# Graph attention and int8 feed-forward on one core: preparation and the first two steps rebuilt

## What was changed

- b1 through W2 and b3 through W4 were two sums of three float32 products each on TensorE, with the bias broadcast to 128 columns. Now VectorE (b1) and GpSimd (b3) scale and add the weight chunks, and TensorE adds up the partitions with four one-column products and one 384-wide product.
- W1 and W2 are loaded in chunks of 128 rows, and the products of A run chunk by chunk; x of group 0 is loaded in two halves.
- x of group 2, the bias rows, Wq and adj of group 1 are loaded after the transposes of group 0.
- In step 0 the high products of the first three Y units come before the wait for the low transpose, and the Y weights are made and released in two halves.
- For groups 0 to 2, ScalarE writes xh straight from x, VectorE writes the float32 normalised x into SBUF and the low part in two halves; before, ScalarE (with GpSimd for half of group 0) normalised into SBUF or, for group 2, PSUM, and then copied.

```diff
@@ sync queue
-            load_x(first, 0, 0)
-            load_w(1, W2)
-            load_w(0, W1)
+            for h, loaded in enumerate((x_first, x_loaded[0])):
+                graphs = slice(2 * h, 2 * h + 2)
+                sp.dma_start(x_t[:, 0, graphs], x_dram[0][:, graphs]).then_inc(loaded, 16)
+            for k in range(C):
+                load_rows(1, k, W2, w_loaded[k // 2])
+                load_rows(0, k, W1, w_loaded[k // 2])
             load_x(first, 0, 1)
             load_adj(first, 0, 0)
+            def load_rest():
+                load_x(first, 0, 2)
+                for n, row in enumerate((b3, b4, bias)):
...
+                sp.dma_start(wq_in[:], Wq.rearrange("(c p) m -> p c m", p=P)).then_inc(wq_loaded, 16)
+                load_adj(first, 0, 1)
...
             normalised_t(Step(sp, -1, True), 1, xl_done, xl, xt_lo, xt_lo_in)
+            load_rest()
@@ tensor, prep
-                pe.wait_ge(bwide_ready, 2)
-                summed(take(), D + 1, lambda k: bwide[:, 0, k, :], lambda k: w_in[:, 1, k, :])
-                summed(take(), D, lambda k: bwide[:, 1, k, :], lambda k: w4t[:, k, :])
+                accs = [take() for i in range(C)]
+                for k in range(C):
+                    pe.wait_ge(w_loaded[k // 2], 16 * (4 if k < 2 else 2))
+                    for i in range(C):
+                        mm = pe.matmul(accs[i][:, 0:D + 1], w_in[:, 0, k, P * i:P * (i + 1)], w_in[:, 1, k, :],
+                                       start=(k == 0), stop=(k == C - 1))
...
+                columns()
                 pe.wait_ge(yw_ready, 1)
+            def columns():
+                bank = ps[:, 5, :]
+                pe.wait_ge(c_ready, 1)
+                for j in range(C):
+                    pe.matmul(bank[:, j:j + 1], c_sum[:, P * j:P * (j + 1)], filler[:, 0:1], start=True, stop=True)
+                pe.matmul(bank[:, C:C + 1], filler[:], c_sum[:, D:D + 1], start=True, stop=True).then_inc(prep_pe, 1)
+            def bias_row():
+                pe.wait_ge(b_folded, 2 * C - 1)
+                pe.matmul(ps[:, 6, 0:D], filler[:], b_sum[:], start=True, stop=True).then_inc(prep_pe, 1)
@@ tensor, first_ys
                 pe.wait_ge(xt_hi_in, landed(t, 1))
+                early = []
+                for p, n in enumerate(FIRST[0:3]):
+                    if p == 2:
+                        pe.wait_ge(prep_sb, 1 + 4 * C)
+                    acc, pairs = y_pairs(t, half, n)
+                    lows = [pair for k, pair in enumerate(pairs) if k % 3 == 2]
+                    product(acc, [pair for k, pair in enumerate(pairs) if k % 3 < 2], closes=False)
+                    early.append((n, acc, lows))
+                a_maxima()
                 pe.wait_ge(xt_lo_in, landed(t, 1))
-                for p, n in enumerate(FIRST[0:6]):
...
+                for n, acc, lows in early:
+                    product(acc, lows, opens=False).then_inc(y_ps[n], 1)
+                y_unit(t, half, FIRST[3])
+                bias_row()
+                pe.wait_ge(yw_ready, 2)
+                pe.wait_ge(v_ready, 1)
+                y_unit(t, half, FIRST[4])
+                pe.wait_ge(prep_sb, 2 + 4 * C)
+                y_unit(t, half, FIRST[5])
                 pe.wait_ge(a_ready, 1)
@@ scalar
+            def x_first_high(g):
+                act.wait_ge(nm1_done, g + 1)
+                act.wait_ge(xt_hi_in, landed(Step(act, 0, True), g))
+                for i in range(G):
+                    ins = nc.scalar.activation(xh[:, :, i], x_t[:, g, i].rearrange("p (c m) -> p c m", c=C), ACT.Identity,
+                                               bias=nm1[:, i:i + 1], scale=rs1[:, i:i + 1])
+                    if i == G // 2 - 1:
+                        ins.then_inc(xh_half, 1)
+                ins.then_inc(xh_done, 1)
@@ vector, prep
+                def fold_c(k):
...
+                    if k == 0:
+                        return nc.vector.tensor_scalar(c_sum[:], w_in[:, 1, k, :], bcol[:, 0, k:k + 1], None, ALU.mult)
+                    return nc.vector.scalar_tensor_tensor(c_sum[:], w_in[:, 1, k, :], bcol[:, 0, k:k + 1], c_sum[:],
+                                                          ALU.mult, ALU.add)
...
                 spread(BY_Y, 0, 2 * C).then_inc(max_ready, 1)
+                x_first_norm(0)
...
-                x_low(first, 0, (0, G // 2))
...
-                for i in range(G):
-                    stats1(first, 0, 1, i)
-                means1(first, 1)
+                fold_c(2).then_inc(c_ready, 1)
+                x_first_low(0)
...
+                weights_y_low(0)
                 for i in range(C):
                     dve.wait_ge(prep_sb, 2 + 3 * C + i)
                     greatest(2 * C + i, a32[:, i, 0:D])
...
                 spread(BY_A, 2 * C, 3 * C + 1).then_inc(max_ready, 1)
-                y_low(first, 0, FIRST[0])
+                weights_y_low(1)
...
+                for i in range(G):
+                    stats1(first, 0, 1, i)
+                means1(first, 1)
+                y_low(first, 0, FIRST[0])
+            def x_first_norm(g):
+                dve.wait_ge(nm1_done, g + 1)
+                for i in range(G):
+                    ins = nc.vector.tensor_scalar(x1[:, 1, i], x_t[:, g, i], rs1[:, i:i + 1], nm1[:, i:i + 1],
+                                                  ALU.mult, ALU.add)
+                chain(ins)
@@ vector, steps 0 and 1
             def first_step(t, half):
+                a_low()
                 y_low(t, half, FIRST[1])
                 keeps(t, half)
-                a_low()
                 column_bias()
-                x_low(t, 1, (0, G // 2))
                 y_low(t, half, FIRST[2])
+                x_first_norm(1)
                 y_low(t, half, FIRST[3])
-                for i in range(G):
-                    stats1(t, 0, 2, i)
-                means1(t, 2)
-                prior(t, half)
-                prior_maxima(t)
+                x_first_low(1)
...
@@ gpsimd
             pool.wait_ge(prep_chain, 1)
+            bias_fold()
             coefficients1(Step(pool, 0, True), 0)
-            first_half(Step(pool, 0, True))
             coefficients1(Step(pool, 0, True), 1)
```

More of the change, by code:

```diff
@@ L384, in xn_of @@
         def xn_of(t, ahead):
-            early = t.peeled and t.value + ahead < 2
+            early = t.peeled and t.value + ahead < 3
             return x1[:, 1] if early else xn
@@ L433, in _ @@
                 for k in range(C):
[L434 to L437 removed]
+                    load_rows(n, k, w, loaded[k])
+            for h, loaded in enumerate((x_first, x_loaded[0])):
[4 more added lines that the diff above has]
+                load_rows(0, k, W1, w_loaded[k // 2])
             load_x(first, 0, 1)
             load_adj(first, 0, 0)
[L440 to L445, removed]
+            def load_rest():
+                load_x(first, 0, 2)
+                for n, row in enumerate((b3, b4, bias)):
+                    sp.dma_start(brow[:, n, :], row.rearrange("(a d) -> a d", a=1).to_broadcast([P, D])
+                                 ).then_inc(b_loaded, 16)
+                sp.dma_start(wq_in[:], Wq.rearrange("(c p) m -> p c m", p=P)).then_inc(wq_loaded, 16)
+                load_adj(first, 0, 1)
             def normalised_t(t, half, made, src, dst, into):
                 sp.wait_ge(ident_ready, 1)
[L450 to L451 removed]
                 sp.wait_ge(made, t + 2)
@@ L606, in product, with y_pairs @@
                 return mm
-            def y_unit(t, half, n):
+            def y_pairs(t, half, n):
                 i, second = divmod(n, 2)
@@ L616, in y_unit @@
                               (xt_lo[:, half, k, rows], yw_hi[:, k, cols])]
-                product(y_bank(t, n)[:, 0:hi - lo], pairs).then_inc(y_ps[n], 1)
+                return y_bank(t, n)[:, 0:hi - lo], pairs
+            def y_unit(t, half, n):
+                acc, pairs = y_pairs(t, half, n)
+                product(acc, pairs).then_inc(y_ps[n], 1)
             def q_unit(half, j):
@@ L917, in prep @@
[L917 to L921, removed]
-                                         scale=w_scale[:, BY_Y:BY_Y + 1]).then_inc(yw_hi_ready, 1)
[L923 to L926, removed]
+                act.wait_ge(prep_pe, C + 1)
@@ new lines, in prep @@
+                nc.scalar.activation(w_in[:, 1, :, D], ps[:, C, C:2 * C], ACT.Copy)
+                copy(bcol[:].rearrange("p n c -> p (n c)"))
+                for half in range(2):
+                    for i in range(C):
+                        copy(y32[:, i, D * half:D * (half + 1)])
+                x_first_high(0)
+                act.wait_ge(scale_ready, 1)
+                weights_y(0)
+                for i in range(C):
+                    copy(a32[:, i])
+                copy(c4[:])
@@ L1072, in second_step @@
                 exps_att(t, NOSELF)
+                x_first_high(2)
                 y_high(t, half, 2)
@@ L1230, in stats1 @@
             def stats1(t, quarter, ahead, i):
```

(85 more changed lines are left out.)

120 lines of the change are left out of this document (57 added, 63 removed).

## The program it belongs to

```python
# x (64, 128, 384) f32, adj (64, 128, 128) int32, W1..W4 (384, 384) f32, Wq (384, 384) int8
def gnn(x, adj):
    q, k = x @ W1.T + b1, x @ W2.T + b2
    att = einsum('bnd,bmd->bnm', q, k) / 28.0
    dia = softmax(where(adj == 0, NEG, att)); prior = softmax(where(adj == 0, NEG, 6.0 * adj))
    fusion = softmax(where(adj == 0, NEG, dia * prior))
    g1 = (fusion @ x) @ W3.T + b3
    noself = softmax(where(adj == 1, NEG, att))
    return g1 + (noself @ g1) @ W4.T + b4
def ffn(x):
    x8 = clip(round(x / 0.02), -128, 127).astype(int8)
    return (x8 @ Wq).astype(float32) * 0.0002 + bias
x = x + gnn(layernorm(x), adj)
x = x + ffn(layernorm(x))
```

## Baseline

| | |
|---|---|
| median of three runs | 462.17 us (462.08 to 462.35) |
| the profiled execution | 463.12 us, its span 461.3 us |
| granted TensorE clock | 0.996 |
| TensorE matmul busy | 450.2 us (98%) |
| VectorE busy | 416.3 us (90%) |
| ScalarE busy | 355.2 us (77%) |
| GpSimd busy | 245.6 us (53%) |
| 12 to 24 us: TensorE, VectorE, ScalarE, GpSimd busy | 11.81, 10.38, 7.81, 6.15 us of 12 |
| 24 to 36 us: the same | 10.60, 11.14, 8.94, 7.14 us of 12 |
| statistics of group 1 on VectorE | four operations, 1.92 us, begun at 22.88 us |

### Its profile

The page is one execution under the profiler, slowest core; times in us unless marked ns, Lnnn a source line. Parts: engine busy times, 40 slices in busy tenths (PEclk is TensorE's granted clock), DMA queues, the critical chain, the costliest instruction groups (busy, mean ns, idle before and its releaser), DMA issues.

```text
span 461.3 us, 9618 instructions
## 1 busy us (share of the span) xinstructions
PE 450.2 (98%) x3074; PEld 273.1 (59%) x3074; DVE 416.3 (90%) x1027; ACT 355.2 (77%) x877; POOL 245.6 (53%) x411
## 2 busy tenths in 40 slices
PE   9989999999999999999999999999999999999985
PEld 7555565565656565565656565565656566565652
DVE  2898898999999999999999999999999999788994
ACT  4666959697896969698796969698796969758852
POOL 0548358463847466463747455363647456435370
PEclk9999999999999999999999999999999999999998
DMA  8926356577795969789796978789696967543145
GB/s 267 284 49 200 87 138 126 118 179 150 173 186 144 198 173 194 108 194 145 162 188 144 200 174 162 131 191 160 153 188 154 206 161 120 108 70 58 24 70 171
DMA packets 140774, 70.45 MB, mean 153 GB/s; under 512 B 107050, under 2 KB 140723, under 8 KB 140723
## 3 DMA queue, kind: packets, MB, share of 16 engines
q1 hardware_dynamic: 133312, 58.82, 56.3%
q0 software_dynamic: 7392, 11.01, 15.6%
q10 hardware_dynamic: 18, 0.00, 0.0%
HBM read 19.88 MB, written 23.59 MB: 94 GB/s over the span
## 4 chain that ended last, share of the span: by engine, by line
PE 72%; DVE 12%; ACT 4%; issue 4%; POOL 3%; DMA 2%; SPq 1%; POOLq 0%; DVEq 0%; ACTq 0%
PE ps L605 72%; DVE y_lo L1360 1%; DVE q_lo L1384 1%; ACT ex L961 1%; DVE st L1235 1%; SPq L454 1%; DMA y<-y 1%; DVE f L1464 1%; DVE xl L1253 1%; DMA xt_lo<-xl 1%; ACT w_in L1025 1%; POOL w_in L1865 1%; POOL rs L1841 1%; DVE x L1373 1%; ACT ps L985 1%
## 5 line engine op out<-in xcount | busy, mean ns | idle before, releaser
L605 PE MATMUL ps<-yw_hi,xt_hi 128*128 128x385 f16 (+1 forms) x384 | 125.2, 326 | 1.5 <-DMA xt_lo<-xl 1.5
L605 PE MATMUL ps<-yw_hi,xt_lo 128*128 128x385 f16 (+1 forms) x384 | 125.0, 325 | 0.0
L605 PE MATMUL ps<-yw_lo,xt_hi 128*128 128x385 f16 (+1 forms) x384 | 124.9, 325 | 0.0
L961 ACT ACTIVATE ex<-masked,ebias,k_att 128x128 f32<-128x128 f32 x188 | 90.2, 482 | 9.6 <-POOL ebias L1907 5.6
L1360 DVE TENSOR_TENSOR y_lo<-ps,y_hi 128x385 f16<-128x385 f32 (+1 forms) x128 | 67.1, 546 | 5.3 <-ACT y_hi L956 3.6
L956 ACT ACTIVATE y_hi<-ps 128x385 f16<-128x385 f32 (+1 forms) x128 | 57.8, 480 | 9.1 <-PE ps L605 9.1
L1838 POOL TENSOR_SCALAR ve<-mv 128x4 f32<-128x4 f32 x31 | 17.2, 556 | 84.4 <-DVE mv L1245 76.5
L1994 POOL TENSOR_TENSOR x_t<-x_t,b 128x384 f32<-128x384 f32 x64 | 62.0, 1004 | 0.0
L1003 ACT ACTIVATE q_hi<-ps,c_s 128x512 f16<-128x512 f32 x48 | 32.8, 686 | 35.0 <-PE ps L605 35.0
L605 PE MATMUL ps<-xt_lo,a_hi 128*128 128x512 f16 x144 | 54.6, 379 | 0.0
L605 PE MATMUL ps<-xt_hi,a_lo 128*128 128x512 f16 x144 | 54.6, 379 | 0.0
(11 more groups left out here) (182 smaller groups left out, 1060.8 us busy)
## 6 DMA issues: line engine op xcount, KB each, us to landing
x_t<-x SPq DMA_DIRECT2D x16, 768.0 KB, 6.9
out<-brow SPq DMA_DIRECT2D x14, 768.0 KB, 4.5
out<-w_in POOLq DMA_DIRECT2D x14, 768.0 KB, 7.2
adj_t<-adj SPq DMA_DIRECT2D x16, 256.0 KB, 3.1
w_in<-L_gnn_W SPq DMA_DIRECT2D x6, 192.0 KB, 2.8
w_in<-L_gnn_W SPq DMA_DIRECT2D x2, 576.0 KB, 8.0
out<-w_in SPq DMA_DIRECT2D x4, 192.0 KB, 2.0
out<-x SPq DMA_DIRECT2D x4, 192.0 KB, 1.9
```

The lines of the kernel that those rows point to most:

```text
L605: mm = pe.matmul(acc, st, mv, start=(opens and n == 0), stop=(closes and n == len(pairs) - 1))
L961: ins = nc.scalar.activation(ex[:, kind, i], masked[:, kind, i], ACT.Exp, bias=ebias[:, kind, i:i + 1], scale=k_att[:], accum_out=esum[:, ...
```

## Expected

TensorE, busy 98% of the span, was taken to bound the kernel if VectorE keeps up. From 462.2 us, 1.4 us at the q products and 0.2 us for ScalarE, together 1.6, gave 460.6 us, range 458.6 to 462.0.

## On the chip

Run time went up by 0.83%.

| | before | changed |
|---|---|---|
| median of six runs | 462.25 us | 466.63 us (466.04 to 467.65) |
| ratio to before, 95% interval | 1 | 1.0083 (1.0067 to 1.0100) |
| profiled execution, its span | 463.12 us, 461.3 us | 466.04 us, 464.2 us |
| mean granted TensorE clock | 0.996 | 0.989 |
| TensorE, VectorE, ScalarE, GpSimd busy | 450.2, 416.3, 355.2, 245.6 us | 450.8, 421.4, 352.4, 243.8 us |

The account below looks back on a forecast made before the run.

Parts of the forecast that it names:

- The start of Y: Preparation, step 0: with the first half of the Y weights done near 22.8 us, Y starts there instead of at 25.4.
- The low part of A (a_lo): VectorE, preparation: ends at about 33.0 us as before; TensorE, done with six units near 32, waits for it until 33.0.
- The size of the removed work: TensorE, preparation: two sums, about 4.0 us together, give way to products of about 1.0 us; some 3 us go.
- of some 4.5 us of work and waits only 34.4 - 33.0 = 1.4 us reach the end: Start of the q products: moves from 34.4 to 33.0 us, held by a_lo, so 1.4 us of gain reach the end.
- ScalarE's relief: ScalarE, steps 0 and 1: less work there, counted as 0.2 us of gain.
- The strongest way to the other side: VectorE's longer queue brings a_lo and q remainders 2 us later; TensorE waits there and before the scores; 463.0 us.

## Review

### Why the prediction was wrong

The main cause: of the change, the new handling of group 2 in steps 0 and 1 makes the kernel slower. Its statistics stand at the end of step 0 with GpSimd's coefficients behind them, and its normalising stands ahead of group 0's masks, fusion and P in step 1 (F is the normalised fusion, P the normalised attention without the own node; TensorE multiplies them after P has been turned by a DMA). Put alone into the kernel before, it gave 467.73 us (ratio 1.0109), and from the scores of step 0 to those of step 1 it took 25.32 us instead of 21.15 us; the whole change gave 466.63 us and 25.30 us. This piece between the two starts of scores is called the stretch below.

- **The start of Y, forecast at 22.8 us.** It came at 22.77 us. The high products of three Y units ran while the low half of group 0's transposed x was on its way.
- **The low part of A (a_lo), forecast to end at 33.0 us again, the q products to start from there after a wait.** It ended at 32.35 us, and the q products began at 32.44 us, not 34.41 us, straight behind the Y units and without a wait. The scores of step 0 began 1.53 us early; 1.4 us was forecast.
- **The size of the removed work.** Two sums of about 4.0 us went. What came in their place was put at 1.0 us; the rows show 0.95 us for the four column products (20.33 to 21.28) and 0.81 us for the bias row. Normalising group 0 on VectorE was put at 1.4 us and took 1.64 us. Each was off by less than a microsecond, too little to turn the outcome.
- **The step that failed: "of some 4.5 us of work and waits only 34.4 - 33.0 = 1.4 us reach the end", plus 0.2 us for ScalarE's relief in steps 0 and 1.** The sum stopped at the q products of step 0, and the rest of steps 0 and 1 was taken to cost TensorE nothing. VectorE's normalising of groups 1 and 2 and the move of group 2's statistics stood in no term. But the diff put group 2's statistics (1.94 us), which had run at 36.76 us, behind the score maxima at 47.25 us; GpSimd's coefficients follow them (nm ends at 51.8 us), and ScalarE's high part (2.50 us) and VectorE's normalising (2.11 us, which ScalarE had done before) wait for those. VectorE's low part comes next (1.82 us); it stood there before too, with 1.75 us. Behind them, in the same queues, stood the masks (57.49 instead of 54.80 us), the fusion and P (61.17 instead of 58.55 us). Before, the transpose of P was issued at 59.29 us and landed 3.1 us later, at 62.4 us, and TensorE came to it at 63.1 us, so there were some 0.7 us to spare. TensorE now came 1 us earlier and P 2.6 us later, and it waited 3.06 us, and 0.84 us at the q remainders, the low parts of the q products that the scores need.
- **ScalarE's relief, put at 0.2 us of gain, shows none.** It got rid of a copy (1.45 us), but its remaining 2.50 us moved from the end of step 0, where normalising and copy ran from 44.95 to 48.9 us and TensorE waited for none of it, to 51.84 us, where the high parts of Y, the fused exponentials and then VectorE waited behind them.
- **The strongest way to the other side, VectorE's queue late by 2 us and 463.0 us, was half right.** It was VectorE's queue, but in step 1 and not at a_lo, where it was early. The stretch grew by 4.15 us, the clock came on top, and the time went 3.6 us beyond the 463.0 us.
- **The clock was in no term.** After the wait of 3.06 us it was granted at 0.50, the 1.2 GHz level, from about 65.2 to 72.0 us. From the scores of step 1 to the first row of x it took 5.46 us instead of 3.41 us. With fourteen constant products ahead of the wait the clock stayed at 1.0 and that piece took 3.42 us, so its local price is 2.0 us; but 1.5 us of it was lost again in the next step, where VectorE waited 2.7 us for ScalarE, and the time was 467.66 us, no lower. The Trainium skill ("TensorE: Matmul & The Clock Gate", "Terms") puts the penalty at the throttled time times one minus the clock ratio; for some 6.8 us at one half that would be an estimate of 3.4 us. The trace shows 2.05 us of it: TensorE stood for 0.84 us of that time anyway, and its twelve products with P, 1.41 us instead of 0.83 us, were over before VectorE had the q remainders.
- **Order or amount?** For the stretch it is the amount of VectorE's work, and of its waits, ahead of the q remainders: VectorE was busy for 17.7 us of it before and for 22.9 us in the changed kernel. 2.6 us of other work on VectorE ahead of the masks, in the kernel before, lengthened the stretch by 2.43 us. With P and F put ahead of group 2's work, but two of the three q remainders behind it, VectorE had 22.8 us to do and the stretch was 25.77 us; TensorE only waited elsewhere (4.85 us), and the time was 468.46 us. With the q remainders ahead as well, 4.5 us of VectorE's work went behind the scores, and the stretch was 21.27 us. That did not save the time, though: it was 471.40 us, because GpSimd then idled for 9.97 us at group 3's coefficients and TensorE waited 3.57 and 3.13 us in step 2. Giving groups 1 and 2 back to ScalarE, but later than before, took 467.47 us: VectorE was busy for only 18.8 us of a stretch of 24.85 us, but it waited 4.2 us for ScalarE, and TensorE 2.02 us for VectorE. No run keeps the new preparation and has group 2's work exactly where the kernel before had it; that it would cost nothing there is not shown.
- **What stays open.** In the changed kernel's other runs the mean clock was 0.985 to 0.989 and the time up to 467.65 us. Three kernels with the same preparation showed a fall to 0.50 from about 23.3 to 26.8 us, after a wait of 1.8 us. Filling that wait gave 466.13 us, a ratio of 1.0078 that can't be told from 1.0083. No run separates the rebuilt preparation from the new handling of group 1, nor the statistics, the normalising and the wait for the coefficients of group 2 from one another. That the rebuilt preparation gains anything in the whole time is not shown either; the 1.53 us are a lead at the scores of step 0.

### What to carry to other kernels

When a change moves work into another stage, sum that stage as well, up to the next product that TensorE needs from it. A piece that waits for statistics and coefficients holds up what stands behind it in its engine's queue: with groups 1 and 2 back on ScalarE, VectorE stood for 4.15 us because the high part of Y came behind group 2's normalising and copy. Putting the piece off only moves the bill: the short stretch of 21.27 us ended in the slowest kernel, 471.40 us. A lead won at the front (1.53 us here) leaves less slack at every later wait; before trusting it, look how much slack the next transposes and remainders had (0.7 us here).

### What the runs showed of the hardware that was not expected

- The granted clock fell to 0.50, the 1.2 GHz level, in several places. In the changed kernel TensorE had waited 3.06 us up to 65.09 us, and the clock was down from about 65.2 to 72.0 us. With group 2's part alone in the kernel before, the wait was 3.09 us up to 66.80 us, and the clock fell within it, from about 66.0 to 72.8 us. In three traces it fell from about 23.3 to 26.8 us, after a wait of 1.8 us that ended at 22.6 to 22.8 us, and with groups 1 and 2 back on ScalarE from about 55.0 to 58.3 us, after a wait of 2.02 us that ended at 54.92 us.
- It did not fall in the changed kernel's own trace after a wait of 1.49 us, nor after waits of 1.61 and 1.41 us two microseconds apart. In the kernel with the q remainders put ahead it stayed at 1.00 through a wait of 3.57 us (up to 76.01 us) and on until after 84 us, and fell at the next wait, of 3.13 us. So in these traces the length of a wait alone does not tell whether the clock falls. The Trainium skill ("TensorE: Matmul & The Clock Gate", "Part 1: The HAM clock gate") says that the throttled state is the default and that activity releases it; the trace with the constant products in the wait is in line with that, at 1.00 throughout step 1.
- A power on 4 columns took GpSimd 2.49 us once (31.04 us in the changed kernel), while VectorE worked on a_lo, and 1.0 to 1.3 us in the other 30 rows of that trace. Why the one is longer is not known.
